# The causal mask of a latent-attention block moved from a product to staircase rows and a selection, with sums and values alternating by key tile

### Which function is being tuned?

```python
h = layernorm(x) * (1 + ca) + sa
# 32 heads; queries from a 128-wide latent, keys and values from a 32-wide latent plus 64 rotary columns
scores = einsum("bqhd,bkhd->bhqk", q_full, k_full) * softmax_scale
scores = where(tril(ones((S, S), bool)), scores, finfo.min)
attn = softmax(scores)
x = x + ga * (einsum("bhqk,bkhd->bqhd", attn, v).reshape(B, S, H * VD) @ wo.T)
h = layernorm(x) * (1 + cb) + sb
x = x + gb * (bitlinear(bitlinear(h, w_gate) * bitlinear(h, w_up), w_down))   # ternary weights
```

### What does the change do?

The mask product and its bfloat16 identity are gone. The first score product contracts over all 128 rows: rows 97 to 127 hold a staircase in blocks of 16 keys (k_hi: -2^100 in one block of keys per row; qh: 1 for queries ahead of that block). It is copied into qh once per batch by GpSimd ("stairs"). What is left of the mask inside the diagonal tile is set to zero after the exponential by a selection on GpSimd ("past"), for each pair of heads and key tile, and the sums wait for it. "U" and "V" alternate by key tile, "M" 0 stands behind the second pair, and "D" 7 to 9 stand among the later ones. The loads of wo_g and wv_g are issued by ScalarE in place of SyncE. At the batch boundary with a next batch, row tiles 2 and 3 are transposed before and after the next latents, the latents are copied ahead of row tile 3, their normalization (piece 4) comes before the feed-forward tiles and piece 5 after tile 0, GpSimd forms all four low parts, and "T" and "X" 0 stand one tile later.

```diff
+BLOCK = S // 32
+N_STEP = S // BLOCK - 1
...
-DVE_AFTER = {0: 4, 1: 5}
+DVE_AFTER = {0: 5}
...
-            ("S", 11), ("D", 4), ("U", 0), ("U", 1), ("U", 2), ("U", 3), ("M", 0), ("D", 5), ("D", 6), ("V", 0),
-            ("V", 1), ("D", 7), ("D", 8), ("V", 2), ("V", 3), ("D", 9)]
+            ("S", 11), ("D", 4), ("U", 0), ("V", 0), ("U", 1), ("V", 1), ("M", 0), ("D", 5), ("D", 6), ("U", 2),
+            ("V", 2), ("U", 3), ("D", 7), ("D", 8), ("V", 3), ("D", 9)]
...
-FFN_NEXT = [("F", 0), ("F", 1), ("N", 0), ("T", 0), ("F", 2), ("N", 1), ("X", 0), ("F", 3), ("N", 2), ("Y", 0),
+FFN_NEXT = [("F", 0), ("F", 1), ("N", 0), ("F", 2), ("T", 0), ("N", 1), ("F", 3), ("X", 0), ("N", 2), ("Y", 0),
...
-    ident_b, _ = place("ident_b", (P, P), BF16)
...
+    def stairs(pool, bb):
+
+        if type(bb) is int and bb == 0:
+            pool.wait_ge(tra_done, KC)
+        else:
+            pool.wait_ge(trc_done, bb * TC)
+            alone(pool)
+            pool.wait_ge(h2lo_done, bb * TC)
+            alone(pool)
+        pool.tensor_copy(qh[QD:P, :, :], k_lo[QD:P, :].unsqueeze(1).broadcast_to((P - QD, HG, S))).then_inc(stair_done, 1)
+        pool.wait_ge(stair_done, bb + 1)
...
+            keys, steps = k_hi[QD:P, :].bitcast(F32), k_lo[QD:P, :].bitcast(F32)
+            pool.memset(keys, -2.0 ** 100).then_inc(su_stair, 1)
+            pool.memset(steps, 1.0).then_inc(su_stair, 1)
+            pool.wait_ge(su_stair, 2)
+            pool.affine_select(out=k_hi[QD:P, :], in_=keys, compare_op=ALU.is_ge, fill=0.0, base=0,
+                               pattern=[[1, S]], channel_multiplier=-BLOCK).then_inc(su_stair, 1)
+            pool.affine_select(out=k_lo[QD:P, :], in_=steps, compare_op=ALU.is_ge, fill=0.0, base=-1,
+                               pattern=[[-1, S]], channel_multiplier=BLOCK).then_inc(su_stair, 1)
+            pool.wait_ge(su_stair, 4)
+            pool.affine_select(out=k_hi[QD:P, :], in_=keys, compare_op=ALU.is_ge, fill=0.0, base=BLOCK - 1,
+                               pattern=[[-1, S]], channel_multiplier=BLOCK).then_inc(su_stair, 1)
+            pool.wait_ge(su_stair, 5)
             pool.memset(k_hi[QD:QD + 1, :].bitcast(F32), 1.0).then_inc(su_one, 1)
             pool.wait_ge(su_one, 2)
-            pool.tensor_copy(ident_b[:], ident[:]).then_inc(su_one, 1)
-            pool.wait_ge(su_one, 3)
+            stairs(pool, 0)
...
+                if type(g) is int and g == 0 and p == 0:
+                    sp.wait_ge(stair_done, b + 1)
+                    alone(sp)
...
-                    if first and g + 1 < G:
-                        sp.wait_ge(gw_used, ONE + g + 1)
-                        load_g(g + 1)
...
+            def past(b, g, p, kc):
+
+                u = b * G + g
+                pool.wait_ge(e_done, u * N_S + p * (N_S // 2) + S_END[kc] - N_S // 2)
+                alone(pool)
+                edge = p_of(kc, 2 * p, 2)[:, :, 0:P]
+                pool.affine_select(out=edge, in_=edge, compare_op=ALU.is_ge, fill=0.0, base=0,
+                                   pattern=[[0, 2], [1, P]], channel_multiplier=-1).then_inc(sel_done, 1)
+
             def batch(b, with_next, first):
                 for g in range(G):
+                    for kc in range(TC):
+                        past(b, g, 0, kc)
                     if g + 1 < G:
                         q_low(b, g + 1, 0)
+                    past(b, g, 1, 0)
                     if g + 2 < G:
-                        for which in range(2):
-                            q_sums(b, g + 2, which)
+                        q_sums(b, g + 2, 0)
+                    past(b, g, 1, 1)
+                    if g + 2 < G:
+                        q_sums(b, g + 2, 1)
+                    past(b, g, 1, 2)
+                    past(b, g, 1, 3)
                     if g + 1 < G:
                         q_low(b, g + 1, 1)
-                for t in range(3):
+                for t in range(TC if with_next else TC - 1):
                     low(pool, b, t)
+                if with_next:
+                    stairs(pool, b + 1)
+                    alone(pool)
                 if with_next:
                     for which in range(2):
...
+                            if g + 1 < G:
+                                load_g(g + 1)
...
+                    if with_next and t == TC - 1:
+                        act.wait_ge(x2_done, ONE + (b + 1) * TC)
+                        act_latents(act, b + 1, 4)
                     act.wait_ge(trc_done, b * TC + t + 1)
                     cols = slice(t * P, (t + 1) * P)
                     for k in range(KC):
@@ -906,9 +956,6 @@
                     act.wait_ge(h2_done, b * TC + t + 1)
                     act.activation(h2_hi[:, :, cols], h2[:, :, cols], ACT.Copy).then_inc(h2hi_done, 1)
...
-                if with_next:
-                    act.wait_ge(x2_done, ONE + (b + 1) * TC)
-                    act_latents(act, b + 1, 4)
...
+            load_g(0)
...
+                if i == 0 and g == 0:
+                    pe.wait_ge(stair_done, b + 1)
...
-                pe.matmul(o, k_hi[0:QD + 1, k], qh[0:QD + 1, h0:h0 + nh, kc * P:], start=True, stop=False)
-                pe.matmul(ps_of(kc, nh, bank)[:, :, 0:P], mask[:, S - P:S],
-                          ident_b[:].unsqueeze(1).broadcast_to((P, nh, P)), start=False, stop=False)
+                pe.matmul(o, k_hi[:, k], qh[:, h0:h0 + nh, kc * P:], start=True, stop=False)
                 pe.matmul(o, k_lo[0:QD, k], qh[0:QD, h0:h0 + nh, kc * P:], start=False, stop=False)
                 pe.matmul(o, k_hi[0:QD, k], ql[0:QD, h0:h0 + nh, kc * P:], start=False, stop=True).then_inc(s_done, 1)
 
             def sums(b, g, kc):
                 u = b * G + g
-                pe.wait_ge(e_done, u * N_S + S_END[kc])
+                pe.wait_ge(sel_done, (2 * u + 1) * TC + kc + 1)
...
                 rows_t(1)
                 out_rows(3, range(G // 2, G))
+                rows_t(2)
                 if with_next:
                     pe.wait_ge(x2_done, ONE + b * TC + 2)
                     pe_latents(pe, b + 1, 4)
-                rows_t(2)
+                    rows_t(3)
...
                 gate_up(0, 6, slice(0, S // 2))
-                rows_t(3)
                 if with_next:
                     pe.wait_ge(qa_done, b + 2)
+                else:
+                    rows_t(3)
                 gate_up(1, 4, slice(0, S // 2))
                 pe.wait_ge(h2hi_done, (b + 1) * TC)
                 pe.wait_ge(h2lo_done, (b + 1) * TC)
...
                         dve.tensor_scalar(xn[:, t, :], ut_sb[:, t, 0:D], small_c[:, 12 + 2 * i:13 + 2 * i],
                                           small_c[:, 16 + i:17 + i], ALU.subtract, ALU.mult).then_inc(xc_done, 1)
-                dve.wait_ge(h2lo_done, b * TC + 3)
-                low(dve, b, 3)
+                if with_next:
+                    pieces[4]()
+                else:
+                    dve.wait_ge(h2lo_done, b * TC + 3)
+                    low(dve, b, 3)
```

More of the change, by code:

```diff
@@ L213, in adaln_block @@
     su_modall = sem("su_modall")
+    su_stair = sem("su_stair")
     waits_passed = sem("waits_passed")
@@ L255, in adaln_block @@
     e_done = sem("e_done")
+    sel_done = sem("sel_done")
+    stair_done = sem("stair_done")
     sum_done = sem("sum_done")
@@ L557, in _ @@
             pe.wait_ge(su_id, 5)
-            pe.wait_ge(su_one, 3)
+            pe.wait_ge(su_one, 2)
             pe_rows(pe, 0, 0, 4)
@@ L710, in _ @@
         def _(sp):
-            def load_g(g):
-                sp.dma_start(wo_g[:], wo[:, g * HG:(g + 1) * HG, :]).then_inc(gw_in, 16)
-                sp.dma_start(wv_g[:], wv[:, g * HG:(g + 1) * HG, :]).then_inc(gw_in, 16)
             def spread(g, row, slot):
@@ L772, in batch @@
                     sp.dma_start(gm_sb[:], mod_dram[b + 1, 2 * D:3 * D].partition_broadcast(P)).then_inc(ga_in, 16)
-            load_g(0)
             load_q(0, 0)
@@ L835, in _, with load_g @@
             act.preload_act_table_set("natural_log_exp_and_others")
+            def load_g(g):
+                act.dma_start(wo_g[:], wo[:, g * HG:(g + 1) * HG, :]).then_inc(gw_in, 16)
+                act.dma_start(wv_g[:], wv[:, g * HG:(g + 1) * HG, :]).then_inc(gw_in, 16)
             def copy_abs(b, g, bank):
@@ L1181, in batch @@
                     gate_up(ic, pair, slice(S // 2 if ic < 2 else 0, S))
+            pe.wait_ge(su_stair, 5)
             for kind, i, pair, n in paired(START):
```

### Where does the old version spend its time?

One profiled execution on the slowest core, in us unless ns is written; L12 is line 12 of the kernel. 1 busy time (PEld: TensorE's weight loads), 2 busy tenths in 40 slices (PEclk: granted clock), 3 DMA queues, 4 the chain that ended last, 5 costly groups with the idle time before them and its releaser, 6 DMA issues.

```text
span 1202.4 us, 18658 instructions
## 1 busy us (share of the span) xinstructions
PE 1095.8 (91%) x6278; PEld 696.1 (58%) x6278; DVE 646.1 (54%) x1924; ACT 460.0 (38%) x847; POOL 270.6 (23%) x169
## 2 busy tenths in 40 slices
PE   7737989989879999999879999999879999999897
PEld 1624545545657655565667656565667655564585
DVE  3734565664456466654544466654644566652622
ACT  0532444543322355452322345552322345452321
POOL 1012322420102334330102234330102334230101
PEclk9756899999989999999989999999989999999999
DMA  9831443440001232321001232331001333211000
GB/s 355 274 90 27 85 107 64 84 125 29 9 10 18 71 54 36 46 63 36 10 9 19 73 54 29 52 63 37 10 9 19 78 46 46 36 28 36 10 1 35
DMA packets 33017, 68.63 MB, mean 57 GB/s; under 512 B 4532, under 2 KB 7604, under 8 KB 31828
## 3 DMA queue, kind: packets, MB, share of 16 engines
q1 hardware_dynamic: 32920, 67.39, 24.8%
HBM read 37.71 MB, written 4.24 MB: 35 GB/s over the span
## 4 chain that ended last, share of the span: by engine, by line
PE 59%; DVE 4%; ACT 2%; issue 2%; DMA 1%; POOL 0%; DVEq 0%; POOLq 0%; ACTq 0%; SPq 0%
PE ps L1138 11%; PE ps L1046 7%; PE ps L984 6%; PE ps L981 5%; PE ps L950 5%; PE ps L959 5%; PE ps L985 5%; PE ps L1161 5%; PE ps L991 5%; PE ps L998 3%; PE ps L982 2%; DMA qh<-mrow_sb 1%; PE ps L333 1%; PE ps L966 1%; DVE inter L1308 1%
## 5 line engine op out<-in xcount | busy, mean ns | idle before, releaser
L1213 DVE CUSTOM_DVE_ANT_0 ps<-ps,mask 128x512 f32<-128x512 f32 (+3 forms) x512 | 241.1, 516 | 168.4 <-PE ps L959 164.6
L864 ACT ACTIVATE pts<-ps 128x512 f32<-128x512 f32 (+2 forms) x384 | 198.2, 526 | 240.6 <-PE ps L985 238.1
L799 POOL TENSOR_TENSOR ql<-raw,qh 96x1024 fp32r<-96x1024 f32 x64 | 152.4, 2384 | 389.8 <-ACT qh L851 389.8
L981 PE MATMUL ps<-qh,k_hi 97*128 97x512 f32 (+2 forms) x384 | 176.3, 459 | 16.0 <-DMA qh<-mrow_sb 13.7
L984 PE MATMUL ps<-qh,k_lo 96*128 96x512 f32 (+2 forms) x384 | 172.6, 450 | 0.0
L959 PE MATMUL ps<-k_hi,qh 96*128 96x512 f32 (+3 forms) x512 | 128.0, 336 | 12.4 <-ACT qh L851 10.4
L985 PE MATMUL ps<-ql,k_hi 96*128 96x512 f32 (+2 forms) x384 | 138.9, 362 | 0.0
L959 PEld LDWEIGHTS ps<-k_hi,qh 96*128 96x128 f32 x512 | 88.0, 192 | 55.8 <-DVE mt L1213 28.2
L1046 PE MATMUL ps<-g_sb,ut_sb 128*128 128x512 f32 x256 | 112.8, 594 | 2.6 <-DVE ut_sb L1231 2.6
L950 PE MATMUL ps<-qnT,wq_sb 128*128 128x512 f32 x192 | 104.9, 638 | 6.4 <-PEq L440 5.4
L981 PEld LDWEIGHTS ps<-qh,k_hi 97*128 97x128 f32 x384 | 74.1, 193 | 50.5 <-issue 18.2
(11 more groups left out here) (149 smaller groups left out, 1611.4 us busy)
## 6 DMA issues: line engine op xcount, KB each, us to landing
raw<-st SPq DMA_DIRECT2D x96, 256.0 KB, 5.5
wo_g<-wo SPq DMA_DIRECT2D x8, 1024.0 KB, 8.5
x_sb<-x SPq DMA_DIRECT2D x4, 1024.0 KB, 6.2
x_res<-x SPq DMA_DIRECT2D x4, 1024.0 KB, 5.1
out<-ut_sb SPq DMA_DIRECT2D x16, 256.0 KB, 2.1
gate_raw<-wg SPq DMA_DIRECT2D x1, 2752.0 KB, 23.6
up_raw<-wu SPq DMA_DIRECT2D x1, 2752.0 KB, 13.6
down_raw<-wd SPq DMA_DIRECT2D x1, 2560.0 KB, 17.5
```

The lines of the kernel that those rows point to most:

```text
L799: pool.tensor_tensor(ql[0:QD, h, :], raw[g % 2][0:QD, h, :], qh[0:QD, h, :].bitcast(F32), ALU.subtract).then_inc(lo_done, 1)
L864: act.activation(p_of(kc, h0, nh), ps_of(kc, nh, i % 3), ACT.Exp, scale=SCALE).then_inc(e_done, 1)
L981: pe.matmul(o, k_hi[0:QD + 1, k], qh[0:QD + 1, h0:h0 + nh, kc * P:], start=True, stop=False)
L1213: dve.tensor_tensor_reduce(ps[:, bank, off:off + n], ps[:, bank, off:off + n], mask[:, S - n:S], 1.0, NEG, ALU.add, ALU.max, mt[:, h * TC ...
```

### How long did it take before?

| | |
|---|---|
| median of 3 runs | 1213.63 us (1212.01 to 1220.0) |
| profiled execution | 1204.5 us, span 1202.4 us |
| mean granted clock of TensorE | 0.954 of full |
| TensorE busy | 1095.8 us, 91% of the span |
| VectorE busy | 646.1 us, 54% |
| ScalarE busy | 460.0 us, 38% |
| GpSimd busy | 270.6 us, 23% |
| share of the chain that ended last on TensorE's products | 59% |

### What was expected?

TensorE was taken to set the pace inside a head group, with waits at the three batch boundaries. 1213.6 us less 30 us (mask product) and 20 us (boundaries) gave 1163 us, 1145 to 1188 us in 8 of 10 cases.

### Faster or slower?

New time over old: 0.9618, so faster.

The changed kernel takes 1169.6 us (median of 4 runs, 1162.5 to 1171.9) against 1213.5 us: 0.9618 of the time before, with a 95% interval of 0.9565 to 0.9672. The forecast was 1163 us, 1145 to 1188. The profiled execution took 1169.9 us (span 1167.9 us), 34.6 us less than the profiled one of before. That one was quicker than its median, so differences of these two traces are somewhat smaller than those of the medians.

What follows compares the result with a forecast made beforehand.

Steps and rivals of the forecast that it cites:

- the first part: At the three batch boundaries: copying latents and normalizing them earlier hides most of TensorE's waits, taken as 20 us.
- the second part: Inside the head groups: removing the mask product from TensorE's chain of waits, taken as 30 us.
- The boundary hides most of 26.9 us of waits: At three batch boundaries, TensorE's waits of 9.2 us for copied and 17.7 us for normalized latents mostly vanish: 20 us.
- The 1 us charged for transposing row tile 2: At each batch boundary, transposing row tile 2 without the latent products ahead costs about 1 us.
- The mask product is worth 1.08 us per group: In TensorE's chain: twelve mask products per group, 0.07 or 0.13 us each; 34.6 us over 32 groups, taken as 30.
- The wider contraction: In the first score product on TensorE: contracting over more rows adds no columns.
- The selections on GpSimd take 0.4 us: On GpSimd, eight selections per group, 3.2 us of a 19 us group, should be done before the late sums.
- Alternating sums and values needs no term: On TensorE, value products leave the gaps between the last maxima; the gap before the last maximum stays about the same.
- The strongest way to no gain: GpSimd reaches selections late; TensorE stands 1.7 us per group before a sum, 54 us, giving 1218 us; no own chance given.

### Why the time was predicted right and its parts were not

The main cause of the measured gain is the new order at the batch boundary. The kernel before with nothing but that order took 1176.1 us against 1212.9 us: 36.8 us of the 43.9 us that the whole change gains. The removed mask product, the staircase, the selections, the alternation and the moved loads add 6.5 us to that. The forecast had 20 us for the first part and 30 us for the second. One was 16.8 us too small, the other 23.5 us too large, and 1163 us came close to 1169.6 us because the two errors nearly cancelled. That is luck.

- *The boundary hides most of 26.9 us of waits; 20 us taken.* The mechanism was right and the term too small. One wait was misread: of four waits for the normalized latents the start was given the longest, 7.6 us, but the start's is 4.8 us, the one that is left in the changed kernel. So 9.2 us and 20.5 us lay at the three boundaries, and all of it went. What the sum left out besides is the clock behind the waits. In the kernel before, TensorE idled for most of 608 to 616 us at one boundary; the windows of that stretch (busy us and instructions of PE, PEld, DVE, ACT and POOL, then the granted clock, the DMA share and GB/s):

```profile
608.00:612.00 4.00, 0.88 (x4) 0.38 (x2) 2.74 (x14) 0.63 (x1) 0.00 (x0) 1.00 0.00 0
612.00:616.00 4.00, 0.66 (x3) 0.67 (x4) 3.25 (x13) 0.00 (x0) 0.00 (x0) 0.59 0.00 0
616.00:620.00 4.00, 4.00 (x15) 3.38 (x14) 0.69 (x1) 1.28 (x2) 0.00 (x0) 0.55 0.00 0
620.00:624.00 4.00, 4.00 (x19) 3.25 (x18) 0.92 (x2) 1.23 (x2) 0.00 (x0) 1.00 0.00 0
```

  The wait ended at 615.3 us. In the next window TensorE was busy throughout, and the granted clock was 0.55. With only the boundary's order changed, the three stretches from a batch's last normalization of sums to the next batch's first one fell from 401.8 to 370.4 us in the traces. Of these 31.4 us, TensorE's idle time gave 24.8 us (37.8 to 13.0 us; less than the 29.7 us of waits that went, as small new ones came), and its busy time on the same products 6.6 us (363.9 to 357.3 us). The mean granted clock in the three went from 0.95, 0.96 and 0.97 to 1.00, 0.97 and 1.00. The medians differ by more, 36.8 us, since the profiled execution of before, 1204.5 us, was a quick one. The 1 us charged for transposing row tile 2 without the latent products ahead did not appear: no wait for it stands at these boundaries before or after.

- *The mask product is worth 1.08 us per group, 30 us in all.* This step of the sum failed, though not at the product, which was priced too low. In the chain of the kernel before, behind a mask product over one head (the first two lines) and behind one over two heads (the last two), the second and third score products took:

```profile
487.71 0.29 PE ps L984
488.00 0.23 PE ps L985
...
491.71 0.23 PE ps L984
491.94 0.23 PE ps L985
```

  In the changed kernel's chain such a second product takes 0.23 to 0.24 us. So a one-head mask product cost 0.07 us and 0.06 us more on its successor, a two-head one 0.13 us: by these rows an estimate of 12 x 0.13 = 1.6 us per group. It shows where nothing hides it. With the sums of rotated queries first on GpSimd in both, and the same list on TensorE, the kernel before took 1199.0 us and the changed kernel 1121.7 us. The boundary's order is part of that difference, but not of these: the period from one group to the next went from 19.2 to 17.7 us, and the 28 periods inside the batches from 562.2 to 522.3 us. In the change as it was measured the period fell only from 19.2 to 18.7 us and the 28 periods by 3.1 us, for the next group's scores then waited for the transfer of the row maxima: 27.9 us in 28 waits, against 13.7 us in 10 before. The wider contraction cost nothing that the chain shows: the first score products of 512 columns take 0.23 to 0.24 us before and after.

- *The selections on GpSimd take 0.4 us and come in time.* They took 0.407 us, and no sum waited for one. The step that failed is the thought that they could only hurt at the sums. GpSimd works through its list in order: the selections and a low part of 2.4 us stood ahead of its sums of rotated queries, and these start three 256 KB transfers. With the mask product gone, the group gave this row of steps less time as well. The 4 KB of row maxima stand in the same queue behind the 256 KB ones, and the next group begins with them: in one group the last query transfer landed at 471.8 us and the maxima at 472.03 us. With only GpSimd's order changed, so that the query sums come first, the kernel took 1132.0 us against 1169.6 us, and these waits fell from 27.9 to 7.8 us. Transposing the maxima 1.3 us earlier changed nothing (1168.7 us), as the transfer in front stayed where it was. About half of what the new order of GpSimd gave is the clock again: between the two traces TensorE's idle time fell by 17.8 us and its busy time on the same 5894 products by 20.3 us (1059.1 to 1038.8 us), with a mean granted clock of 0.951 and then 0.967.

- *Alternating sums and values needs no term.* True of the time measured: with the old list, four sums in one run and the values in two, the changed kernel took 1171.1 us, the same. It was wrong as a statement on TensorE: with the query sums first on GpSimd, the old list took 1121.7 us and the alternating one 1132.0 us. Value products that stood between the last maxima had covered VectorE's work; moved ahead of it they leave TensorE 7.4 us of waits for maxima in 28 groups, against 0.3 us in one.

- *The strongest way to no gain: GpSimd late at the sums, 1.7 us per group.* The engine was the right one and the wait the wrong one. The query sums' place in GpSimd's order cost the changed kernel 37.6 us and, tried in the kernel before, 16.2 us there. The difference, some 21 us, is most of the 23.5 us by which the second part fell short; it is a subtraction and not a run of its own.

The Trainium skill ("DMA: Bandwidth & Descriptors", section on queues, rings and completion order) says that SyncE's transfers go to rings of their own, one on each of the 16 engines, and that each engine consumes its descriptors in ring order. The trace agrees: issued at 468.77 us behind query transfers that began at 463.78 us, the 4 KB landed at 472.03 us, and with the maxima transposed earlier it was issued further ahead and took 5.59 us in one group.

Still open is what the selections alone cost: a kernel without them, with the new scores, was not tried. Nor were the moved loads of wo_g and wv_g tried by themselves, or the parts of the boundary's order one by one.

### What carries over to other kernels?

When an engine that works in order gets new work, look for what stands behind that work in its queue, and follow it on to the transfers it starts and to the transfers behind those, as well as to the consumer of the new work. When a product comes off the pace-setting engine, ask which chain through other engines had been just short enough, as it now has less time, and read its price from its successor's row as well as from its own. A change of order that measures as nothing may be hidden by another limit: here an order that cost 10 us showed no difference until a transfer was moved out of the way. And a sum that comes out right says little of its terms until each part has been run alone.

### What did the runs show of the hardware?

A short wait can cost more than itself. In the changed kernel one score product waited 0.57 us for the row maxima, soon after a wait of 0.26 us for VectorE; the windows around it:

```profile
490.50:491.00 0.50, 0.00 (x0) 0.00 (x0) 0.43 (x3) 0.00 (x0) 0.00 (x0) 1.00 0.00 0
491.00:492.00 1.00, 0.96 (x3) 0.77 (x4) 1.00 (x5) 0.00 (x0) 0.00 (x0) 0.62 0.00 0
492.00:493.00 1.00, 1.00 (x4) 0.81 (x3) 0.93 (x3) 0.43 (x1) 0.00 (x0) 0.50 0.00 0
493.00:494.00 1.00, 1.00 (x4) 0.60 (x4) 0.67 (x1) 0.32 (x2) 0.00 (x0) 0.50 0.00 0
494.00:495.00 1.00, 1.00 (x6) 1.00 (x5) 0.00 (x0) 0.67 (x3) 0.39 (x1) 0.67 0.00 0
```

The granted clock went to 0.50 (1.2 GHz) while TensorE was busy throughout, and score products that took 0.23 us in the chain took 0.43 us. Waits of nearly the same size one group earlier (0.26 and 0.46 us) left the clock at 1.00. Over the first batch's seven periods the mean granted clock was 0.92 in the changed kernel and 0.98 with the query sums first on GpSimd.

A small transfer waited for the large ones ahead of it. The 4 KB of row maxima took 1.76 us from issue to landing in a group with no query transfer ahead, and 3.2 us and more behind three of 256 KB, up to 5.95 us in the second batch with the maxima transposed earlier.
